# Indirect DMAs interleaved with masks and splits, and expert chunks handled in pairs

## The diff under test

On GpSimd, in attention: the mask that covered the last and the second key block in one instruction becomes two, and the scatters are sent one at a time, with a mask or a split between two of them. On GpSimd, in the expert loop: the copy or the subtract of a split stands between the two indirect DMAs of a block, one of them in each of the first 24 blocks; after that a fill of a small buffer stands in its place. On ScalarE and VectorE: the first two chunks of an expert block are taken by one instruction, the third by another, and the gates `sg` have two buffers.

```diff
@@ -58,7 +58,8 @@
 ST_PARTS = [[(0, 0)], [(3, 0), (1, P)], [(2, 0)]]
 NST = 12
 
-PRIME_HID, PRIME_Y = FC, 3
+HP = 2
+PRIME_HID, PRIME_Y = 2 * HP, 3
 
 
 def first_misc(s):
...
@@ -266,12 +267,13 @@
         edn = sb("edn", [P, NX, FC, E], F32, ffn)
         w_hi = [sb(f"w_hi{i}", [P, 2, F], F32R, ffn) for i in range(2)]
         w_lo = [sb(f"w_lo{i}", [P, 2, F], F32R, ffn) for i in range(2)]
-        sb("rest_before_even_strips", [P, 4 * S + 2 * NG * S - 4 * 2 * F], F32, ffn)
+        pause = sb("pause", [P, S], F32, ffn)
+        sb("rest_before_even_strips", [P, 3 * S + 2 * NG * S - 4 * 2 * F], F32, ffn)
         xg = [sb(f"xg{i}", [P, 2, ER], F32, ffn) for i in range(2)]
         xgT_hi = [sb(f"xgT_hi{i}", [P, 2, P], F32R, ffn) for i in range(2)]
         xgT_lo = [sb(f"xgT_lo{i}", [P, 2, P], F32R, ffn) for i in range(2)]
         hidT = [sb(f"hidT{i}", [P, FC, BLK], F32, ffn) for i in range(2)]
-        sg = sb("sg", [P, FC, BLK], F32, ffn)
+        sg = [sb(f"sg{i}", [P, FC, BLK], F32, ffn) for i in range(2)]
         y_sb = [sb(f"y_sb{i}", [P, 2, E], F32, ffn) for i in range(2)]
         xn_hi = sb("xn_hi", [P, T], F32R, ffn)
         xn_lo = sb("xn_lo", [P, T], F32R, ffn)
...
@@ -361,7 +363,15 @@
             return bank[{B - 2: 0, B - 1: 1}[b]] if isinstance(b, int) and b >= B - 2 else bank[7]
 
         def expert_bank(par, c):
-            return bank[((0, 1, 2), (3, 6, 5))[par][c]]
+            return bank[((0, 1, 2), (5, 6, 3))[par][c]]
+
+        def expert_half(par, h, a):
+
+            banks = (mx_pair[0][:], st_banks[:, 1:3, :])[par] if h == 0 else bank[(2, 3)[par]][0:FR, None, :]
+            return banks[:, :, a * BLK:(a + 1) * BLK]
+
+        def of_half(t, h):
+            return t[:, 0:2, :] if h == 0 else t[0:FR, 2:3, :]
 
         def shared_banks(c):
             return [(bank[4], bank[5]), (bank[0], bank[1]), (bank[2], bank[3])][c]
...
@@ -638,11 +648,16 @@
                 pool.affine_select(out=diag, in_=diag, compare_op=ALU.is_ge, fill=0.0, base=0,
                                    pattern=[[0, HG], [1, P]], channel_multiplier=-1).then_inc(masked, 1)
 
-            def mask_second_and_last(n):
-                diag = probs_by_block[n % 2][:, 0:2].rearrange("p c h w -> p (c h) w")
+            def mask_last(n):
+                diag = probs_by_block[n % 2][:, 0]
                 pool.wait_ge(st_free, used_up("S", n, 7))
                 pool.affine_select(out=diag, in_=diag, compare_op=ALU.is_ge, fill=0.0, base=0,
-                                   pattern=[[0, 2 * HG], [1, P]], channel_multiplier=-1).then_inc(masked, 1)
+                                   pattern=[[0, HG], [1, P]], channel_multiplier=-1).then_inc(masked, 1)
+
+            def mask_second(n):
+                diag = probs_by_block[n % 2][:, 1]
+                pool.affine_select(out=diag, in_=diag, compare_op=ALU.is_ge, fill=0.0, base=0,
+                                   pattern=[[0, HG], [1, P]], channel_multiplier=-1).then_inc(masked, 1)
 
             def mask_third(n):
                 diag = probs[n % 2][:, 8:10, :].rearrange("p u (h w) -> p (u h) w", h=2)[:, :, 0:P]
...
@@ -744,8 +759,8 @@
                     split((s + 5) // 4, 0)
                 elif s % 4 == 0 and 4 <= s <= 24:
                     split((s + 4) // 4, 1)
-                elif s > SLOTTED:
-                    scatter_next(2)
+                if s > SLOTTED:
+                    scatter_next(1)
                 if s == SLOTTED:
                     choose_rows(0)
                 mask_first(s)
...
@@ -757,7 +772,10 @@
                     choose_rows(1)
                 if s > SLOTTED:
                     scatter_next(1)
-                mask_second_and_last(s)
+                mask_last(s)
+                if s > SLOTTED:
+                    scatter_next(1)
+                mask_second(s)
                 if s == 0:
                     late_scales()
                 if s == 2:
...
@@ -767,14 +785,21 @@
                 if s == SLOTTED:
                     keep_slots()
                 if s >= SLOTTED:
-                    scatter_next(2 if s % 4 == 2 else 1)
+                    scatter_next(1)
             mask_third(GROUPS - 1)
 
             x_chunks = [(xn_hi[:, i * S:(i + 1) * S], xn_lo[:, i * S:(i + 1) * S], xnT[:, i * S:(i + 1) * S]) for i in range(B)]
             splits = x_chunks + [(sgu_hi[:, a], sgu_lo[:, a], sgu[:, a]) for a in range(2)] + [
                 (sdn_hi[:, 0:2], sdn_lo[:, 0:2], sdn[:, 0:2]),
                 (sdn_hi[0:FR, 2], sdn_lo[0:FR, 2], sdn[0:FR, 2])]
-            every = NBLK // (len(splits) + 1)
+
+            def split_part(i):
+                hi, lo, whole = splits[i // 2]
+                if i % 2 == 0:
+                    pool.tensor_copy(hi, whole).then_inc(shared_high, 1)
+                else:
+                    pool.wait_ge(shared_high, i // 2 + 1)
+                    pool.tensor_tensor(lo, whole, hi.bitcast(F32), ALU.subtract).then_inc(shared_split, 1)
 
             for t in range(NBLK):
                 pool.wait_ge(y_rows_kept, t + 1)
...
@@ -782,14 +807,16 @@
                 for k in range(2):
                     pool.indirect_dma_start(y_tok, bass.IndirectOffsetOnAxis(ap=y_rows[:, t, k:k + 1], axis=0),
                                             y_sb[t % 2][:, k, :], None).then_inc(y_st[t % 2], 16)
-                if t == 0:
-                    pool.wait_ge(aT_st, 16 * B)
-                    pool.wait_ge(w_late, 16 * 5)
-                if t % every == 0 and t // every < len(splits):
-                    hi, lo, whole = splits[t // every]
-                    pool.tensor_copy(hi, whole).then_inc(shared_high, 1)
-                    pool.wait_ge(shared_high, t // every + 1)
-                    pool.tensor_tensor(lo, whole, hi.bitcast(F32), ALU.subtract).then_inc(shared_split, 1)
+                    if t == 0 and k == 0:
+                        pool.wait_ge(aT_st, 16 * B)
+                        pool.wait_ge(w_late, 16 * 5)
+                    if k == 0 and t < 2 * len(splits):
+                        split_part(t)
+                    elif k == 0:
+                        first = 2 * len(splits)
+                        if t > first:
+                            pool.wait_ge(paused, t - first)
+                        pool.memset(pause[:], 0.0).then_inc(paused, 1)
 
             def low_parts(b, par, chunks=range(FC)):
                 n = at(b, par)
...
@@ -945,14 +972,16 @@
             def values(n, kb, part=slice(0, S)):
                 b, g = divmod(n, NG)
                 if kb == 0 and part.start == 0:
-                    pe.wait_ge(masked, 3 * n + 1)
+                    pe.wait_ge(masked, 4 * n + 1)
                     pe.wait_ge(st_free, used_up("v", b))
                     if n >= GP and n % GP == 0:
                         pe.wait_ge(av_out, n // GP)
-                if kb in (1, 3):
-                    pe.wait_ge(masked, 3 * n + 2)
+                if kb == 3:
+                    pe.wait_ge(masked, 4 * n + 2)
+                if kb == 1:
+                    pe.wait_ge(masked, 4 * n + 3)
                 if kb == 2:
-                    pe.wait_ge(masked, 3 * n + 3)
+                    pe.wait_ge(masked, 4 * n + 4)
                 w = S - kb * P
                 for j in range(HG):
                     dst = av_bank[32 * j:32 * j + DW, kb * P:S]
...
@@ -1146,7 +1175,7 @@
                     pe.wait_ge(xg_split, held(pe, n + 1))
                     pe.wait_ge(w_split, held(pe, n + 1))
                     if not (isinstance(n, int) and n < 2):
-                        pe.wait_ge(hid_done, held(pe, FC * (n - 1) + PRIME_HID))
+                        pe.wait_ge(hid_done, held(pe, HP * (n - 1) + PRIME_HID))
                 x_hi, x_lo = (w[par][:].rearrange("p k m -> p (k m)") for w in (xgT_hi, xgT_lo))
                 for c in chunks:
                     m = min(P, F - c * P)
...
@@ -1155,12 +1184,13 @@
                         pe.matmul(dst, w_hi[par][:, a, cols], x_hi, start=True, stop=False)
                         pe.matmul(dst, w_hi[par][:, a, cols], x_lo, start=False, stop=False)
                         ins = pe.matmul(dst, w_lo[par][:, a, cols], x_hi, start=False, stop=True)
-                    ins.then_inc(gu_done, 1)
+                    if c:
+                        ins.then_inc(gu_done, 1)
 
             def down(t, par, col):
 
                 n = at(t, par)
-                pe.wait_ge(hid_done, held(pe, FC * (n + 1) + PRIME_HID))
+                pe.wait_ge(hid_done, held(pe, HP * (n + 1) + PRIME_HID))
                 pe.wait_ge(y_out, held(pe, n + PRIME_Y))
                 w = edn[:].rearrange("p x c e -> p (x c e)")
                 for k in range(2):
...
@@ -1462,16 +1492,15 @@
                 n = at(t, par)
                 act.wait_ge(xg_tr, n + 1)
                 if not (isinstance(n, int) and n < 2):
-                    act.wait_ge(gu_done, FC * (n - 1))
+                    act.wait_ge(gu_done, HP * (n - 1))
```

(30 more changed lines are left out.)

## The computation

```python
def _ffn(x, gw, uw, dw):
    return jax.nn.silu(x @ gw.T) * (x @ uw.T) @ dw.T

xn = _layernorm(x, axis=-1)
# attention: causal softmax, 16 heads of width 8
w = jnp.einsum('bhqd,bhkd->bhqk', q, k) / dk
a = jnp.einsum('bhqk,bhkd->bhqd', softmax(w * mask - (1.0 - mask) * NEG_BIG), v)
# experts: top 2 of 8, weights normalised over the two
logits = xf @ gate_w.T
topw, topi = jax.lax.top_k(softmax(logits), 2)
routed = sum over experts of _ffn(xf, expert_gate, expert_up, expert_down) * comb
out = x + attention(xn) + shared_ffn(xn) + routed
```

## Where the time went without the edit

| | |
|---|---|
| median of 3 runs | 493.17 us (493.02 to 500.42) |
| span of the profiled execution | 531.4 us |
| TensorE busy | 501.7 us, 94% of the span |
| VectorE busy | 377.2 us, 71% |
| ScalarE busy | 354.6 us, 67% |
| GpSimd busy | 325.2 us, 61% |
| an attention stage in the profile, (302 - 37) / 32 | 8.3 us |
| an Exp of 256 columns, of 512 columns | 0.388 us, 0.599 us on average |
| a mask of 512 elements a partition; a split (copy, subtract) | 0.64 us; 0.61 + 1.28 us |
| attention ends, expert loop ends (in the profile) | at about 302 us, at about 460 us |

### One profiled run, no edit

How to read it: one execution, slowest core, us unless ns; L and a number is a source line. 1 busy time by engine, 2 the same in 40 slices (tenths; PEclk the granted TensorE clock), 3 DMA queues, 4 the chain that set the end, 5 groups by cost and what they waited for, 6 DMA issues and landing times.

```text
span 531.4 us, 13695 instructions
## 1 busy us (share of the span) xinstructions
PE 501.7 (94%) x4527; PEld 332.9 (63%) x4528; DVE 377.2 (71%) x719; ACT 354.6 (67%) x824; POOL 325.2 (61%) x420
## 2 busy tenths in 40 slices
PE   8999999999999899999899999999988999999995
PEld 3445554554545345454444599888888988877772
DVE  7888889989888597887773375555655655368884
ACT  2598888798687676776667665555555655476672
POOL 6767545445787677785776456666665665575521
PEclk9999999999899898997879999999999999999997
DMA  5556353303035425231111222222212223255652
GB/s 169 179 180 202 122 186 112 104 22 112 22 106 201 154 78 170 89 135 52 32 33 46 62 76 60 64 59 64 64 59 61 68 64 104 75 162 171 178 157 59
DMA packets 55901, 54.68 MB, mean 103 GB/s; under 512 B 8433, under 2 KB 42577, under 8 KB 55601
## 3 DMA queue, kind: packets, MB, share of 16 engines
q1 hardware_dynamic: 50736, 44.12, 26.8%
q0 software_dynamic: 4544, 9.35, 5.3%
q10 hardware_dynamic: 576, 0.62, 0.3%
HBM read 20.77 MB, written 18.68 MB: 74 GB/s over the span
## 4 chain that ended last, share of the span: by engine, by line
PE 80%; ACT 6%; DVE 4%; issue 3%; another core or an unknown queue 2%; ACTq 1%; SPq 1%; DMA 1%; POOL 1%; DVEq 0%; POOLq 0%
PE av_bank L967 15%; PE st_banks L940 15%; PE av_bank L1169 10%; PE mx_pair L1157 4%; PE mx_pair L1155 3%; PE mx_pair L1156 3%; PE mx_pair L914 3%; DVE neg_max L1707 3%; PE mx_pair L924 2%; PE st_banks L839 2%; ACT probs L1368 2%; PE av_bank L982 2%; PE st_banks L855 2%; PE mx_pair L977 2%
## 5 line engine op out<-in xcount | busy, mean ns | idle before, releaser
L1707 DVE TENSOR_REDUCE neg_max<-mx_pair 128x2 fp32r<-128x256 f32 (+3 forms) x256 | 201.1, 819 | 37.8 <-PE mx_pair L924 28.9
L1368 ACT ACTIVATE probs<-st_banks 128x512 f32<-128x512 f32 (+1 forms) x384 | 179.2, 529 | 57.8 <-PE st_banks L940 52.3
L940 PE MATMUL st_banks<-q_st,k_st 32*128 32x384 f32 (+3 forms) x512 | 121.7, 404 | 6.2 <-issue 2.2
L783 POOL DMA_INDIRECT y_tok<-y_sb,y_rows x78 | 77.5, 994 | 68.1 <-ACT y_sb L1481 49.4
L940 PEld LDWEIGHTS st_banks<-q_st,k_st 32*128 32x128 f32 x512 | 61.4, 186 | 86.1 <-ACT probs L1368 54.4
L967 PE MATMUL av_bank<-probs,v_wide 128*18 128x128 f32 (+2 forms) x1272 | 99.8, 407 | 0.0
L914 PE MATMUL mx_pair<-k_st,q_st 31*128 31x256 f32 (+3 forms) x512 | 91.2, 394 | 3.6 <-DVE a_tok L1719 1.8
L685 POOL DMA_INDIRECT sorted_x<-xn_rows,slot_idx x64 | 63.0, 984 | 13.5 <-issue 12.9
L644 POOL TENSOR_SCALAR_AFFINE_SELECT probs<-probs 128x1024 f32<-128x1024 f32 x32 | 34.9, 1092 | 51.3 <-ACT probs L1368 49.9
L1169 PE MATMUL av_bank<-edn,hidT 128*128 (+1 forms) x468 | 59.9, 277 | 4.4 <-ACT y_sb L1481 4.1
L1169 PEld LDWEIGHTS av_bank<-edn,hidT 128*128 128x128 f32 (+1 forms) x468 | 55.2, 191 | 7.9 <-issue 7.9
(11 more groups left out here) (228 smaller groups left out, 900.2 us busy)
## 6 DMA issues: line engine op xcount, KB each, us to landing
sorted_x<-zeros SPq DMA_DIRECT2D x13, 387.0 KB, 3.3
xg<-sorted_x SPq DMA_DIRECT2D x39, 129.0 KB
q_st<-q_hi SPq DMA_DIRECT2D x14, 256.0 KB
k_st<-k_hi SPq DMA_DIRECT2D x14, 256.0 KB
picked<-y_tok SPq DMA_DIRECT2D x14, 256.0 KB, 4.1
egu<-in_e_gu SPq DMA_DIRECT2D x2, 1408.0 KB
x_all<-in_x SPq DMA_DIRECT2D x8, 256.0 KB, 4.0
q_st<-m_sq SPq DMA_DIRECT2D x128, 2.0 KB
```

The source lines that it names most:

```text
L783: pool.indirect_dma_start(y_tok, bass.IndirectOffsetOnAxis(ap=y_rows[:, t, k:k + 1], axis=0), y_sb[t % 2][:, k, :], None).then_inc(y_st[t ...
L940: ins = pe.matmul(st_banks[:, i % 3, lo:lo + w], k_st[buf][32 * j:32 * j + 32, g, kb * P:(kb + 1) * P], q_st[buf][32 * j:32 * j + 32, g, k ...
L1368: act.activation(dst, src, ACT.Exp, scale=SCALE).then_inc(st_free, 1)
L1707: ins = dve.tensor_reduce(neg_max[:, g, 0, h:h + 2, qb], mx_pair[i % 2][:, :, lo:lo + (qb + 1) * P], AX.X, ALU.max, negate=True)
```

## Forecast, written ahead of the run

TensorE was taken to set the pace in late attention and the expert loop. From 493.2 us, 3 us came off for the expert loop, with zero for attention and for later stores: 490 us, range 484 to 496 us.

## On the chip

The edit cost 1.7% of the run time.

The changed kernel takes 502.75 us (501.30 to 503.03, 4 runs) against 494.77 us for the kernel before on the same chip (493.02 to 500.42, 4 runs). The ratio is 1.0171, with a 95% interval of 1.0132 to 1.0210: slower by about 8 us, where 490 us was forecast. The profiled execution took 501.30 us, of which its span is 499.6 us.

What follows compares the result with a forecast made beforehand.

Steps and rivals of the forecast that it cites:

- a loss that was counted as zero: Attention, the GpSimd half of the change: split masks and rearranged scatters were forecast to cost the kernel zero us.
- masks are made most of a stage before their use, so TensorE shouldn't wait: Attention: about 9.1 us of GpSimd work against 8.3 us per stage in six split stages, yet zero cost to TensorE.
- The rival: Attention, six split stages: masks or weight splits come 1 us late in each, about 497 us; no chance of its own.
- the gain of 3 us for the expert loop: Expert loop: shorter ScalarE and VectorE work wins back a third of 9.5 us of TensorE idle time, 3 us.
- I have no row that ties this to the scatters. I count zero: Attention: TensorE's granted clock fell to 0.86 in the profile, not tied to the scatters; effect of the change zero.
- the 9.5 us of TensorE idle time: Expert loop: TensorE idle 6.0 us for xgT_lo and 3.5 us for y_sb, both following late spells of ScalarE.

## Review

### Why the prediction was wrong

The forecast was 490 us, with a range of 484 to 496 us and a chance of 7% for slower by over 2%. Measured were 502.75 us against 494.77 us: above the range, and the other way. A change of 1.7% (1.3 to 2.1%) may still lie within the 2% that had a chance of 84%, but that is luck: it came from a loss that was counted as zero.

**The main cause.** The change sends four indirect scatters in every attention stage from stage 14 on, where the kernel before sent two in the six stages in which GpSimd also splits queries or keys. Three more scatters in four stages, at 0.98 us and 0.17 us ahead of each, are 3.45 us. GpSimd then needs 33.0 us for four stages, two of them with a split, and TensorE sets a pace of 29.8 us. It falls about 3.2 us further behind with every four stages, and once its lead is used up the values multiply waits for masks. With only the count of scatters in a stage changed in the kernel before, the time was 500.77 us (ratio 1.0125, 1.0084 to 1.0166); with the count put back in the changed kernel it was 497.21 us (1.0065, 1.0023 to 1.0107).

**The step that failed: "masks are made most of a stage before their use, so TensorE shouldn't wait".** The work of a split stage was right: 9.1 us were forecast and 9.2 us measured. The lead was too small, and it was taken as if each stage began afresh. In a second trace of the unchanged kernel the first mask of a stage was done 3.3 to 4.0 us before its use, about half of a stage of 7.5 us, and each split stage of the changed kernel takes 1.7 us off that. A stage without a split has 7.3 us of work for 7.5 us of time, so it gives back only 0.2 us. The lead went from 3.2 to 2.0 us and then to nothing within the first pair of split stages, at 164 us, and the second and third pairs stopped TensorE for over 2 us in total each, around 190 to 198 us and 225 to 232 us. Over the six split stages the forecast's own figures (9.1 us of work in a stage of 8.3 us) also add up to 4.8 us; a sum over the cycle of four stages would have shown the shortfall ahead of the run.

**The stage was also read too long.** 8.3 us came from a trace of an execution of 531 us, when the median was 493 us. The second trace gives 240 us for 32 stages, 7.5 us. That gap of 38 us was put down to the records of the profile, which is wrong: the profiled executions of the other kernels took what the others took (501.30 us beside 502.64 to 503.03 us in the changed kernel). An unusual trace was read as the usual one.

**The rival had the right mechanism.** The forecast named as the strongest way to the other side that "GpSimd falls behind in the six split stages and masks or weight splits come 1 us late in each", about 497 us; its own terms (493.2 - 3 + 6) give 496.2 us. The masks did come late, and TensorE's idle time grew by 5.6 us from 160 to 240 us, near the six assumed. Two terms made the sum too low. One is the gain of 3 us for the expert loop, which didn't come. The other is the clock. "I have no row that ties this to the scatters. I count zero" fits the word scatters and misses the step by way of the waits: after each of the two stops the granted clock was at 0.50 for several us (a mean of 0.62 over 9 us and 0.57 over 8 us). With the attention half of the change alone, 502.16 us, the same two lows stood in the same places, and with the scatter count alone the clock was 0.83 from 220 to 240 us.

**How much the clock is worth is less than the two traces suggest.** The second trace of the kernel before had no low at all, but most executions of that kernel have some: in ten of them the mean clock over the span was 0.981 to 0.993 nine times and 1.000 once. Eight executions of the unchanged kernel at 0.984 to 0.986 took 495.2 to 496.6 us, and the changed kernel, at 0.983 to 0.986, took 501.30 to 503.03 us. About 6 us of the loss are there at the same mean clock, which fits the 5.6 us of added idle time; that leaves an estimate of some 2 us for the lower clock. That each of the two lows follows a stop is seen in the traces; that the stop causes it was not tried by itself. Lows without a stop occur too: with the loop half of the change alone the clock was 0.70 from 132 to 136 us after 4 us in which TensorE was busy for 3.92.

**The term of 3 us for the expert loop: right about the engines, wrong about the path.** The forecast took 0.1 to 0.2 us a block off ScalarE and about as much off VectorE, and that holds: from 320 to 420 us ScalarE's busy time fell from 70.1 to 66.9 us, 0.12 us for each of some 27 blocks. VectorE's fell from 70.2 to 63.5 us, about 0.24 us, a part of it in the subtracts of the weights (0.95 to 0.89 us on average). But the 9.5 us of TensorE idle time that a third of it was taken from belong to the unusual trace. In the second trace of before TensorE is busy for all of 320 to 440 us, and there is nothing to win. The stretch from first to last `down` is 137.7 us before and after. With the loop half of the change alone the kernel took 495.79 us (1.0052, 1.0013 to 1.0090).

**What stays open.** About half a per cent is unexplained. The loop half alone, the changed kernel with the old scatter count and the kernel before with only its mask split in two (495.60 us) all came out 0.4 to 0.7% above before. With the old scatter count in the changed kernel, TensorE waits 2.6 us for the first sorted rows, as the last scatter goes 5 us later. The trace of the loop half alone is 5.8 us longer than the second trace of before: 3.1 us ahead of the first `down`, where its clock has lows in code that the edit didn't touch, 1.1 us in the loop (below), and 1.6 us behind it, where the clock is 0.78 and 0.68 between 484 and 490 us. As the kernel before has such lows in most of its executions, they may be chance; that was not settled.

### What to carry to other kernels

Add up an off-path engine's work over the whole cycle that repeats, and compare it with the pace of the engine that bounds and with the lead it has. A helper engine with 7.3 us of work in half of its 7.5 us stages and 9.2 us in the others is the bound there, though the page has it busy for 67% of the whole span. Spreading work evenly in count crowds it in time when some stages already hold other work. Count what the stages still have free, and mind the end, where the next part waits for the last piece. Check first that the trace read is of an execution near the median: the two traces of the kernel before were 38 us above it and 3 us below, and neither showed its usual clock.

### What the runs showed of the hardware

An indirect DMA on GpSimd that starts while VectorE runs the subtract of the weights (`w_lo`, both inputs in SBUF, 0.89 us) takes longer: it ends 0.83 to 0.86 us after that subtract does. With the loop half of the change alone (two chunks by one instruction, and a split between a block's two indirect DMAs) 24 of 78 started so, 0.05 us or more into the subtract, and their median was 1.53 us; the other 54 took 0.95 to 0.99 us. The start has to lie inside: in the second trace of the kernel before, seven that started between 0.03 us ahead of the subtract and 0.04 us into it took 0.96 to 0.97 us, and one that started 0.05 us into it took 1.68 us. Three instructions of the trace of the loop half (start us, us, engine, line):

```profile
380.06 0.89 DVE L1751 TENSOR_TENSOR w_lo<-egu,w_hi 128x704 fp32r<-128x704 f32 x1 [0.41 <-ACT w_hi L1400]
380.21 1.58 POOL L800 DMA_INDIRECT y_tok<-y_sb,y_rows  x1 [0.17 <-issue]
...
382.10 0.96 POOL L800 DMA_INDIRECT y_tok<-y_sb,y_rows  x1 [0.30 <-issue]
```

So whether a block pays 0.6 us on GpSimd depends on when its DMAs start, and not on the loop's code alone. In the trace of the loop half alone GpSimd was busy 102.0 of 120 us from 320 us on, against 88.6 us in the changed kernel. The copy of the results waited 20.8 us in all for the stores, and the loop took 138.8 us from first to last `down`, against 137.7 us.

An indirect DMA costs GpSimd's own time: the 64 scatters of 128 rows took 0.987 us each on the engine, apart from the transfer. By the Trainium skill, "GPSIMD Engine Reference", "When to use GPSIMD", two of its cores write the descriptors of a DMA that it issues. The busy rows show that GpSimd is taken for that time, and not which of its cores work. In the chain from 164 to 197 us it is this time that stands between the masks, and no transfer.
